# Adaptive-norm transformer block: first tiles reordered, gates taken by batch

**Trace summary.** How to read it: one execution, slowest core, us unless ns; L and a number is a source line. 1 busy time by engine, 2 the same in 40 slices (tenths; PEclk the granted TensorE clock), 3 DMA queues, 4 the chain that set the end, 5 groups by cost and what they waited for, 6 DMA issues and landing times.

```text
span 1751.6 us, 26254 instructions
## 1 busy us (share of the span) xinstructions
PE 1718.5 (98%) x8342; PEld 1442.8 (82%) x8342; DVE 1215.1 (69%) x2286; ACT 993.9 (57%) x1798; POOL 1006.6 (57%) x1657
## 2 busy tenths in 40 slices
PE   5999999999999999999999999999999999999998
PEld 4888988898888888888888888888888888888887
DVE  4777777777776666666666678766766666666666
ACT  2766676666655555555555556555555555555553
POOL 5653465426382847566574859383937465574843
PEclk7999999999999999999999999999999999999999
DMA  4100000011111111021211111312301011121101
GB/s 106 31 25 19 20 31 19 14 36 54 25 40 38 61 23 50 25 49 37 37 37 37 49 27 46 61 54 92 106 16 61 25 49 27 47 36 37 37 13 61
DMA packets 92057, 72.52 MB, mean 41 GB/s; under 512 B 11024, under 2 KB 90128, under 8 KB 91920
## 3 DMA queue, kind: packets, MB, share of 16 engines
q1 hardware_dynamic: 91776, 70.79, 15.6%
q10 hardware_dynamic: 144, 0.07, 0.0%
HBM read 62.32 MB, written 8.52 MB: 40 GB/s over the span
## 4 chain that ended last, share of the span: by engine, by line
PE 95%; DVE 2%; issue 1%; DMA 1%; ACT 1%; POOL 0%; SPq 0%; DVEq 0%; POOLq 0%; ACTq 0%
PE bank L1034 13%; PE bank L1036 13%; PE bank L1035 13%; PE bank L995 11%; PE bank L997 11%; PE bank L996 11%; PE bank L919 3%; PE bank L945 3%; PE bank L959 3%; PE bank L906 2%; PE bank L907 2%; PE bank L908 2%; PE bank L848 2%; PE bank L940 1%; PE bank L941 1%
## 5 line engine op out<-in xcount | busy, mean ns | idle before, releaser
L1299 ACT ACTIVATE g_sb<-c_sb,b_cols 128x512 f32<-128x512 f32 x384 | 276.6, 720 | 401.1 <-DVE c_sb L1733 294.9
L1610 DVE TENSOR_TENSOR h_lo<-g_sb,h_hi 128x512 fp32r<-128x512 f32 x512 | 390.5, 783 | 103.1 <-ACT h_hi L1303 102.6
L1034 PE MATMUL bank<-h_hi,w_both 128*128 128x512 f32 x1024 | 399.0, 390 | 0.0
L1036 PE MATMUL bank<-h_lo,w_both 128*128 128x512 f32 x1024 | 398.8, 389 | 0.0
L1035 PE MATMUL bank<-h_hi,w_both 128*128 128x512 f32 x1024 | 398.6, 389 | 0.0
L1889 POOL TENSOR_TENSOR h2f<-h2f,y_sb 128x256 f32<-128x256 f32 x216 | 200.8, 962 | 286.3 <-DVE y_sb L1634 286.3
L995 PE MATMUL bank<-t_hi,w_hi 128*128 128x512 f32 x896 | 352.1, 393 | 6.3 <-DVE c_sb L1733 2.7
L997 PE MATMUL bank<-t_hi,w_lo 128*128 128x512 f32 x896 | 349.3, 390 | 0.0
L996 PE MATMUL bank<-t_lo,w_hi 128*128 128x512 f32 x896 | 349.2, 390 | 0.0
L1303 ACT ACTIVATE h_hi<-c_sb,b_cols 128x512 fp32r<-128x512 f32 x384 | 272.6, 710 | 0.0
L1036 PEld LDWEIGHTS bank<-h_lo,w_both 128*128 128x128 f32 x1024 | 192.3, 188 | 40.3
(11 more groups left out here) (177 smaller groups left out, 2899.7 us busy)
## 6 DMA issues: line engine op xcount, KB each, us to landing
w_raw<-w_dram SPq DMA_DIRECT2D x128, 256.0 KB, 2.9
g_rows<-gates_scratch SPq DMA_DIRECT2D x32, 512.0 KB, 8.7
x_sb<-x_dram SPq DMA_DIRECT2D x32, 128.0 KB, 2.2
x_scratch<-x_sb SPq DMA_DIRECT2D x32, 128.0 KB, 1.7
x_slabs<-x_scratch SPq DMA_DIRECT2D x4, 512.0 KB, 7.6
out_dram<-x_slabs SPq DMA_DIRECT2D x4, 512.0 KB, 3.0
h2f<-x_scratch SPq DMA_DIRECT2D x4, 512.0 KB, 3.5
wmod_raw<-wmod_dram SPq DMA_DIRECT2D x4, 256.0 KB, 3.5
```

The lines of the kernel that those rows point to most:

```text
L1034: nc.tensor.matmul(o, w_hi, h_hi[:, ring, :], start=first, stop=False, skip_group_check=True)
L1036: done_ = nc.tensor.matmul(o, w_hi, h_lo[:, ring, :], start=False, stop=last, skip_group_check=True)
L1299: nc.scalar.activation(g_sb[:, m % 2, :], source, ACT.Gelu_apprx_tanh, bias=bias).then_inc(act_g, 1)
L1610: nc.vector.tensor_tensor(h_lo[:, m % RING, :], g_sb[:, m % 2, :], h_hi[:, m % RING, :].bitcast(F32), ALU.subtract).then_inc(dve_lo, 1)
```

**Old kernel.**

- median of 3 runs: 1751.71 us
- the profiled execution, its time / its span: 1753.44 / 1751.6 us
- mean granted clock of TensorE, as a share of full: 0.992
- busy: PE / DVE / ACT / POOL: 1718.5 / 1215.1 / 993.9 / 1006.6 us
- PE busy in 0 to 50 us of the span: 28.5 us
- PE busy in 400 to 450 us: 46.8 us
- PE busy in 450 to 500 us: 49.0 us
- mean subtraction of L1610 (`h_lo`, 128x512): 783 ns

**Task.**

```python
mod = (silu(c) @ wmod).reshape(2, 6, 1, 256)      # c (2, 256), wmod (256, 1536)
sa, ca, ga, sb, cb, gb = (mod[:, j] for j in range(6))
ga, gb = ((2 * (g >= 0) - 1) * maximum(abs(g), 0.25) for g in (ga, gb))
h = layernorm(x) * (1 + ca) + sa
q, k, v = rope(h @ Wq.T), rope(h @ Wk.T), h @ Wv.T
x = x + ga * (causal_softmax(q @ k.T * 128 ** -0.5) @ v) @ Wo.T
h = layernorm(x) * (1 + cb) + sb
gate = softmax(h @ Wg + bg); thr = sigmoid(h @ Wt + bt) * 0.125
w = relu(gate - thr); w = w / (sum(w) or 1)       # per token, over 8 experts
eo = gelu(einsum('td,edf->etf', h, W1) + b1) @ W2 + b2
x = x + gb * einsum('te,etd->td', w, eo)
```

**Patch.** The load of `x` tile 1 is issued ahead of that of the qkv weights. For the first four tiles the two modulating steps of `xa` go from POOL to DVE. `wo` becomes three stages: the size of the attention's gate, the product with the output weights, and the expert part's gate. Router gates are made for a batch (16 tiles) at a time, all of batch 1 in the first expert groups. In the first expert group the subtraction `low(0, "c11")` is made after the last of the four sums. `LOADED`, some stage lengths and all of `PATIENCE` get new values, so that the order of every queue in attention can differ. Two reserved buffers, `rest0` and `rest1`, keep addresses apart.

```diff
-G1_STEPS, G2_STEPS, WO_STEPS = 2, 12, 5
+G1_STEPS, G2_STEPS, WO_STEPS = 2, 12, (4, 1, 4)
+XA_DVE = 4
...
-    kinds["wo"] = [("wo", b, 0) for b in range(B)]
-    kinds.update({k: [(k, n, 0) for n in range(HALVES)] for k in ("G1", "G2")})
+    kinds["wo"] = [("wo", b, g) for b in range(B) for g in range(2)] + [("wo", b, 2) for b in range(B)]
+    kinds.update({k: [(k, b, 0) for b in range(B)] for k in ("G1", "G2")})
...
-LOADED = {("x", i, 0, "SP"): 3500.0 + 1000 * i for i in range(XS)}
+LOADED = {("x", i, 0, "SP"): t for i, t in enumerate((3900.0, 6500.0, 10600.0, 11200.0, 15100.0, 15500.0, 15900.0, 16300.0))}
...
 PATIENCE = {
-    "PE": {"aT": 587, "bT": 509, "qkv": 660, "rotT": 491, "Y": 497, "pre": 1430, "gate": 754, "S": 582,
-            "T": 592, "PV": 651},
+    "PE": {"aT": 452, "bT": 777, "qkv": 886, "rotT": 552, "Y": 651, "pre": 1131, "gate": 1051, "S": 717,
+            "T": 815, "PV": 830},
...
                 load_x(0)
                 load_wmod(0, 2, l_wrows)
+                load_x(1)
                 sp.dma_start(wqkv_raw, wqkvT.rearrange("(k p) n -> p k n", p=P)).then_inc(l_wqkv, 16)
-                load_x(1)
...
+                        if g != 1:
+                            step(nc.vector.scalar_tensor_tensor(size, raw, -1.0, raw, ALU.mult, ALU.max), 1)
+                            step(nc.vector.tensor_scalar(size, size, 0.25, None, ALU.max), 2)
+                            step(nc.vector.tensor_scalar(raw, raw, 0.0, 2.0, ALU.is_ge, ALU.mult), 3)
+                            step(nc.vector.scalar_tensor_tensor(raw, raw, 1.0, size, ALU.subtract, ALU.mult), 4)
+                        else:
+                            dve.wait_ge(l_wo, 16)
+                            step(nc.vector.tensor_tensor(wo_ga[:, i, :, :], wo_raw[:], out_gates[:, i:i + 1, 0:D].broadcast_to(
+                                [P, NH, D]), ALU.mult), 1)
...
+                        if i < XA_DVE:
+                            dve.wait_ge(*done(dve_xa, "xa", i))
+                            dve.wait_ge(*rows_made(BATCH[i]))
+                            nc.vector.tensor_tensor(xa[:, i % 2, :], xa[:, i % 2, :], rows[:, BATCH[i], 1, :],
+                                                    ALU.mult).then_inc(dve_affine, 1)
+                            dve.wait_ge(*xa_made(i, 1))
+                            nc.vector.tensor_tensor(xa[:, i % 2, :], xa[:, i % 2, :], rows[:, BATCH[i], 0, :],
+                                                    ALU.add).then_inc(dve_affine, 1)
...
                         nc.vector.tensor_tensor(p1_u3[:], bank_g, u2[:], ALU.add).then_inc(dve_u3, 1)
-                        low(n, "c11")
+                        if n > 0:
+                            low(n, "c11")
...
                         nc.vector.tensor_tensor(c_sb[:, 0, :], bank_h, u2[:], ALU.add).then_inc(dve_c12, 1)
+                    if n == 0:
+                        low(n, "c11")
```

More of the change, by code:

```diff
@@ L30 @@
 GT = NT // 2
-HALVES = TILES // GT
 PAIRS = 2
@@ L43 @@
 SPLIT_FROM = 2
-WHOLE_SLOTS, SPLIT_SLOTS = 2, 3
+WHOLE_SLOTS = 2
+SPLIT_SLOTS = 3
 EARLY = 2 * SPLIT_FROM
@@ L63 @@
 TIME = [t for _, t in SEQ]
-HALF_ENDS = [POS[u // 2, u % 2 * GT + GT - 1] for u in range(HALVES)]
-HALF_ORDER = sorted(range(HALVES), key=lambda u: HALF_ENDS[u])
 QUARTER_ENDS = [POS[n // 4, n % 4 * 4 + 3] for n in range(QUARTERS)]
@@ L69 @@
 LATE = {("Y", TILES - 1, 0), ("xb", TILES - 1, 0), ("bT", TILES - 1, 0), ("norm", TILES - 1 + BEHIND, 0),
-        ("rstd", TILES - 1 + BEHIND, 0), ("gate", QUARTERS - 1, 0), ("G1", HALVES - 1, 0), ("G2", HALVES - 1, 0)}
+        ("rstd", TILES - 1 + BEHIND, 0), ("gate", QUARTERS - 1, 0), ("G1", B - 1, 0), ("G2", B - 1, 0)}
 SPLIT_PHASES = (1650, 1350, 1600, 2400, 1500)
@@ L78, in ok, with logits_by @@
     return 0 <= i < TILES
+def logits_by(b):
+    return max(QUARTER_ORDER.index(4 * b + n) for n in range(4))
 def groups_of(i):
@@ L140 @@
 PT_SLOT, PT_BEFORE = {**WHOLE_SLOT, **SPLIT_SLOT}, {**WHOLE_BEFORE, **SPLIT_BEFORE}
-LOADED = {("x", i, 0, "SP"): 3500.0 + 1000 * i for i in range(XS)}
-LOADED.update({("wmod", 0, 0, "SP"): 5500.0, ("wmod", 1, 0, "SP"): 11000.0, ("wmod", 2, 0, "SP"): 13000.0,
-               ("wqkv", 0, 0, "SP"): 7500.0, ("cos", 0, 0, "SP"): 10000.0, ("wo", 0, 0, "SP"): 12000.0,
-               ("silu", 0, 0, "DVE"): 4600.0})
+LOADED = {("x", i, 0, "SP"): t for i, t in enumerate((3900.0, 6500.0, 10600.0, 11200.0, 15100.0, 15500.0, 15900.0, 16300.0))}
+LOADED.update({("wmod", 0, 0, "SP"): 5500.0, ("wmod", 1, 0, "SP"): 11300.0, ("wmod", 2, 0, "SP"): 14700.0,
+               ("wqkv", 0, 0, "SP"): 9200.0, ("cos", 0, 0, "SP"): 10200.0, ("wo", 0, 0, "SP"): 13400.0,
+               ("silu", 0, 0, "DVE"): 3900.0})
 def parts_of(stage):
@@ L169, in parts_of @@
             after.append(("qkv", PRE_AFTER[i], 0, "PE"))
-        return [("PE", 3600 if i in (0, 2) else 1900, after),
+        return [("PE", 3600 if i == 2 else 1900, after),
                 ("ACT", 600, [("pre", i, 0, "PE")]) if what == "gates" else ("DVE", 900, [("pre", i, 0, "PE")])]
@@ L174, in parts_of @@
     if kind == "wo":
-        return [("DVE", 3000, [("pre", PRE.index(("gates", i)), 0, "ACT"), ("wo", 0, 0, "SP")])]
+        return [("DVE", (1500, 1200, 1500)[g], [("pre", PRE.index(("gates", i)), 0, "ACT"), ("wo", 0, 0, "SP"),
+                                                ("wo", i, g - 1, "DVE")])]
     if kind == "norm":
@@ L186, in parts_of @@
     if kind == "xa":
+        if i < XA_DVE:
+            return [("DVE", 1450, [("rstd", i - AHEAD, 0, "POOL"), ("aT", i - 2, 0, "PE"), ("pre", 0, 0, "DVE")])]
         return [("DVE", 420, [("rstd", i - AHEAD, 0, "POOL"), ("aT", i - 2, 0, "PE")]),
@@ L191, in parts_of @@
     if kind == "aT":
-        return [("PE", 218, [("xa", i, 0, "POOL"), ("qkv", i - 1, 0, "PE")]),
+        return [("PE", 218, [("xa", i, 0, "DVE" if i < XA_DVE else "POOL"), ("qkv", i - 1, 0, "PE")]),
                 ("ACT", 390, [("aT", i, 0, "PE"), ("qkv", i - 1, 0, "PE")]),
@@ L198, in parts_of @@
     if kind == "qkv":
-        started = [("wo", B - 1, 0, "DVE")] if i == POS[1, 0] else []
+        started = [("wo", B - 1, 2, "DVE")] if i == POS[1, 0] else []
         parts = [("PE", 1390, [("aT", i, 0, "DVE"), ("wq", 0, 0, "DVE")]),
@@ L239, in parts_of @@
     if kind == "Y":
-        return [("PE", 860, [("O", i, 0, "ACT"), ("wo", BATCH[i], 0, "DVE")]),
+        return [("PE", 860, [("O", i, 0, "ACT"), ("wo", BATCH[i], 1, "DVE")]),
                 ("DVE", 1300, [("Y", i, 0, "PE"), ("xb", i - 2, 0, "DVE")])]
@@ L244, in parts_of @@
     if kind == "G1":
-        last = max(QUARTER_ORDER.index(2 * HALF_ORDER[i] + n) for n in range(2))
-        return [("DVE", 700, [("gate", last, 0, "DVE"), ("G2", i - 1, 0, "DVE")]), ("ACT", 560, [("G1", i, 0, "DVE")])]
+        return [("DVE", 700, [("gate", logits_by(i), 0, "DVE")]), ("ACT", 560, [("G1", i, 0, "DVE")])]
     return [("DVE", 2900, [("G1", i, 0, "ACT")])]
 PATIENCE = {
-    "PE": {"aT": 587, "bT": 509, "qkv": 660, "rotT": 491, "Y": 497, "pre": 1430, "gate": 754, "S": 582,
-            "T": 592, "PV": 651},
-    "ACT": {"aT": 63, "bT": -3272, "qkv": -2147, "rotT": -1890, "O": -1347, "norm": -674, "pre": -2734,
[4 rows of a table removed]
-    "POOL": {"xa": -1590, "rope": -1216, "norm": -1484, "rstd": -169, "traw": -1283, "split": -96},
+    "PE": {"aT": 452, "bT": 777, "qkv": 886, "rotT": 552, "Y": 651, "pre": 1131, "gate": 1051, "S": 717,
+            "T": 815, "PV": 830},
+    "ACT": {"aT": -4842, "bT": 465, "qkv": 67, "rotT": -475, "O": -752, "norm": 252, "pre": -4492, "wq": -3,
[4 rows of a table added]
+    "POOL": {"xa": 311, "rope": -1774, "norm": -583, "rstd": -3599, "traw": 2780, "split": -6008},
 }
@@ L405, in adaln_block @@
         o_out = keep("o_out", [P, 2 * D])
+        KEYS_MORE = 2 * T + (2 * NT - EARLY) * HS - (2 * 7 * UTOK + 2 * D)
+        if KEYS_MORE > 0:
+            keep("rest0", [P, KEYS_MORE])
         with ExitStack() as first:
@@ L444, in adaln_block @@
         y_sb = keep("y_sb", [P, 2, KD, UTOK])
+        if KEYS_MORE > 0:
+            keep("rest1", [P, KEYS_MORE])
         k_hi, k_lo, v_sb, v_hi, v_lo = zip(keys0, keys1)
@@ L458, in adaln_block @@
             wgt_sb, bgt_sb, logits = sb("wgt_sb", [P, KD, NG]), sb("bgt_sb", [P, NG]), sb("logits", [P, TILES, NG])
-            less_max, exps, weights = (sb(n, [P, GT, E]) for n in ("less_max", "exps", "weights"))
-            exp_z, row_a, row_b, thr_a, thr_b = (sb(n, [P, GT]) for n in ("exp_z", "row_a", "row_b", "thr_a", "thr_b"))
+            less_max, exps, weights = (sb(n, [P, NT, E]) for n in ("less_max", "exps", "weights"))
+            exp_z, row_a, row_b, thr_a, thr_b = (sb(n, [P, NT]) for n in ("exp_z", "row_a", "row_b", "thr_a", "thr_b"))
             c_cols = sb("c_cols", [P, KD, B])
@@ L496, in adaln_block @@
         pool_var, pool_ln, pool_xa = sem("pool_var"), sem("pool_ln"), sem("pool_xa")
-        dve_xa, dve_xb, dve_T, dve_V = sem("dve_xa"), sem("dve_xb"), sem("dve_T"), sem("dve_V")
```

(53 more changed lines are left out.)

**Forecast.** TensorE, busy 98% of the span, was taken to bound the kernel, so only idle stretches and half-clock time could be won. 6 + 2 + 1.5 - 1.5 = 8 us gave 1743.7 us, between 1739 and 1749.5 us.

**Effect.** The edit hardly moved the run time (-0.41%).

| | before | after |
|---|---|---|
| median (6 runs each) | 1751.76 us | 1745.32 us |
| lowest to highest | 1750.29 to 1755.49 us | 1744.42 to 1745.85 us |
| ratio after / before | | 0.9959, 95% interval 0.9947 to 0.9971 |
| the profiled execution, its time / its span | 1753.44 / 1751.6 us | 1745.85 / 1744.1 us |
| first qkv / first scores / first projection start | 19.74 / 32.70 / 45.68 us | 13.40 / 25.65 / 39.46 us |

The kernel became faster by 0.41%, about 7 us (6.4 us between the medians). One execution of the kernel before, beside the runs further down, took 2922.46 us at a mean granted clock of 0.555 and is left out of every ratio and range here. The page of the changed kernel gives the same work in less idle time: TensorE's busy time went from 1718.5 to 1717.2 us while the span lost 7.5 us.

The account below looks back on a forecast made before the run.

Parts of the forecast that it names:

- The first qkv comes about 6 us earlier.: Start: tile 1 loaded first and modulation on VectorE bring the first qkv to 13 to 14 us from 19.74 us.
- The split of `wo` frees about 2 us ahead of the first scores.: Ahead of the first scores: VectorE's gate steps hold back the keys' subtraction; splitting them frees perhaps 2 of 4.7 us.
- The moved subtraction takes about 1.5 us out of the wait of 2.7 us in the first expert group.: First expert group: the subtraction (0.78 us) and what it waited for leave TensorE's 2.7 us wait, about 1.5 us won.
- The clock costs about 1 us more.: Start: an earlier start in pieces may keep TensorE longer at granted clock 0.50, costing about 1 us.
- Gates for 16 tiles may cost 0.5 us.: First expert groups: making router gates for 16 tiles there may cost 0.5 us.
- The strongest way to the other side: Attention, 40 to 418 us: new queue order opens waits, 0.4 us per each of 32 tiles, 13 us back, 1756 us.

**Why the prediction was right in its total and not in all its terms.**

The forecast was 1743.7 us, between 1739 and 1749.5 us; 1745.32 us was measured. The ratio 0.9959 is 7 us, where 8 us was summed. The main cause of the gain is the start: 6.2 of the 7.5 us that the profiled span lost lie ahead of the first projection (45.68 us before, 39.46 us after), and with the whole start put back (stage order, load order, modulation on GpSimd, `wo` in one run) the changed kernel took 1754.43 us, not faster than before, though the rest of the change was still in it. (1.6 us of that loss are a wait at the second batch's `wo`, outside the start.) Part of the closeness is luck: the sum had 2 us that did not come where it was looked for and 1.5 us of costs that did not come either, and the two cancel.

- "The first qkv comes about 6 us earlier." It came at 13.40 in place of 19.74 us, 6.3 us, and the first transposition at 10.96 us, where 11 to 12 us was forecast. The reasons given beside the order of the queue, the early load of tile 1 and the modulation on VectorE, don't carry it one at a time: with only the load of tile 1 put back behind the qkv weights the kernel took 1745.17 us, with only the modulation put back on GpSimd 1745.86 us, both the changed kernel's time. Nor does an early qkv pass through by itself: with only the order of the first stages changed, the first transposition came 5.0 us and the first qkv 3.4 us earlier, and the first projection, at 45.94 us, not at all. The prediction added the qkv's gain to the sum as if every later stage followed it. Here it did. That it did because the order of tiles 0 to 3 changed with it fits these runs, but is argued and not shown.
- "The split of `wo` frees about 2 us ahead of the first scores." This is the step that failed. The scores came 7.05 us earlier and the projection 6.2 us, so at the projection nothing was added to the 6.3 us of the qkv: in place of one wait of 4.7 us there are waits of 0.8, 1.3, 0.5 and 1.4 us, the last for the modulation of tile 4 on GpSimd. With `wo` alone made in one run again the kernel took 1748.03 us, 2.7 us more (some 2 us by the ratios, whose intervals overlap). But in its profile the projection came 0.9 us earlier, and TensorE waited 1.6 us at 120.86 us, behind the second batch's `wo`. The size is near the forecast and the place isn't, which is luck.
- "The moved subtraction takes about 1.5 us out of the wait of 2.7 us in the first expert group." The size came out by the eighth group, 1.4 us, and the reason is another. The wait went, and others came in its place: from 410 to 460 us TensorE was idle 4.2 us before and 4.1 us after. What was won is the half speed that followed the wait of 2.7 us, with matmuls of 512 columns 0.43 us apart from 425.1 to 428.1 us; behind the changed kernel's waits of up to 1.5 us they stayed at 0.23 us. With the subtraction put back alone the wait for the sum (`c_sb`) was 2.8 us, half speed followed it again, and the eighth group came 1.6 us later. Of the 1.4 us 0.7 us were given back by the end, and that kernel took 1745.66 us, only 0.3 us more than the changed one, which its interval doesn't tell from nothing.
- "The clock costs about 1 us more." It didn't: between 5 and 46 us the one-microsecond windows at a granted clock of 0.50 hold 12.0 us of TensorE's busy time before and, between 5 and 40 us, 10.0 us after. The stretch at 0.50 from about 12 us on ended near 18.6 us in place of 25.4 us. By an estimate from these figures that is about 1 us of gain, part of the 6.2 us at the projection, since equal matmuls take about twice as long there (0.43 against 0.23 us from start to start).
- "Gates for 16 tiles may cost 0.5 us." They are made in three pieces on VectorE, from 443.5, 483.8 and 494.0 us in the changed kernel (451.8, 492.0 and 502.2 us before). From 440 to 510 us TensorE was busy 69.0 us before and 69.6 us after: no cost.
- The strongest way to the other side, waits in 40 to 418 us opened by the new order of all queues, did not come. TensorE was busy 349.8 of 350 us from 50 to 400 us before, and 349.7 us after. The new weights of the order cost nothing there; whether they win anything there no run shows.

The size of the start's parts is not settled. With only the stages' order up to the first projection taken over, the old kernel took 1751.29 us, 2.5 us less than its runs beside it by the ratio 0.9986 (0.9976 to 0.9995), and TensorE waited 9.1 us for GpSimd (6.7 for modulated tiles, 2.4 for rotary products). The changed kernel without the early load, or without the modulation on VectorE, lost nothing; the old kernel with the new order, which has neither of them and `wo` whole, reached only a third of the gain. That fits parts that stand in for one another, each leaving slack that hides the other's loss. It is not shown: no run took away just the load and the modulation together, and none gave the old kernel the whole new start.

The Trainium skill bears on one of these points. TensorE: Matmul & The Clock Gate, in its section "Wait — 56ns, not 53.3ns?", gives 426.7 ns from start to start for 512 columns at the low clock and 215.7 ns at the high one. At the low clock the trace agrees: the changed kernel's first qkv matmuls start 0.43 us apart. At the high one it is a little slower: those of tile 1, from 19.5 us on, start 0.23 us apart.

**What to carry to other kernels.**

When a bound engine idles only in its first tens of microseconds, price the change at the first stage behind which that engine never waits again, here the first projection, not at the first matmul that moves: 5 us at the first transposition were worth nothing there when only the first stages were reordered. Undoing one piece at a time can show no loss (here the load, and the modulation) while the group carries nearly everything, so run the group undone and the group alone as well. When a wait is taken out, look whether the idle time went or only moved, and at which clock the matmuls behind it run: at the border the idle time stayed at some 4.2 us, and the 1.4 us came from the matmuls that no longer ran at half speed. And where the times of one kernel spread over 4 us, a single profile that shows 4 us is no verdict.

**What the runs showed of the hardware.**

The granted clock of a window can read 1.00 while matmuls run at the half rate. In the changed kernel with the load put back, the window of 10 to 20 us reads 1.00, and the first qkv's matmuls start 0.43 us apart; the second group of lines is from its timeline:

```profile
10.00:20.00 10.00, 6.30 (x19) 4.84 (x20) 7.99 (x23) 3.17 (x10) 4.99 (x13) 1.00 0.99 244
```

```profile
14.95 0.63 PE L977 MATMUL bank<-wqkv_lo,hT_hi 128*128 128x512 f32 x1
15.38 0.63 PE L977 MATMUL bank<-wqkv_hi,hT_lo 128*128 128x512 f32 x1
...
20.35 0.39 PE L977 MATMUL bank<-wqkv_hi,hT_lo 128*128 128x512 f32 x1
20.58 0.40 PE L977 MATMUL bank<-wqkv_hi,hT_hi 128*128 128x512 f32 x1
```

The same holds for the very first product with `wmod`: 3.40 us at 5.47 us in the changed kernel, under a granted clock of 1.00, and 1.88 us for the equal product of the other batch at 37.56 us when the modulation was put back on GpSimd. In these traces the start-to-start times of equal matmuls are the surer reading of the clock.

VectorE's steps lengthen beside GpSimd's. The normalisation of 128x256 took 0.40 us at 9.58 us and 1.22 us at 21.92 us in the changed kernel, where GpSimd's product of 128x384 ran beside it from 21.98 us. The product of `wo`, 128x512, took 1.36 us at 30.70 us in the kernel before, beside GpSimd's product of 128x384 from 30.08 us, and 0.69 us at 21.43 us with `wo` in one run, where GpSimd had only steps on 128x2 elements. GPSIMD Engine Reference in the Trainium skill, in its section Specifications, says that GpSimd shares its SBUF interfaces with VectorE, with contention for VectorE's instructions that have two SBUF inputs or run in a 2-port mode. The product of `wo` has two such inputs and agrees with that, but no run here took GpSimd's work away to show it.
